# Narrow attentions: O's gathers, sums and the reciprocals' store on ScalarE's queue, and near scores first in one step of four

### Which function is being tuned?

```python
# layer 0: b=32, l=256, 16 heads of 8
q, k, v = (x @ W.T + bias, split in heads)
scores = einsum('bhqd,bhkd->bhqk', q, k) / sqrt(8) + alibi_bias_causal
out = einsum('bhqk,bhkd->bhqd', softmax(scores), v)
y = out @ Wo.T + bo
# layer 2: 16 heads of 16 (a real and an imaginary half of 8, whose products are added)
scores = (q_r @ k_r.T + q_i @ k_i.T) / sqrt(8), causal
y = (softmax(scores) @ [v_r, v_i]) @ Wo
x = layernorm(x + y)
```

### Which lines change?

TensorE: in the step `s == 1` the near scores go ahead of the first transposed scores, the second transposed scores behind the far scores, and the output projection ahead of the third. ScalarE's queue issues O's gathers (step 1 of the next batch, two by two, where before all four went at step 3), the sums (step 2) and the reciprocals' store (step 0); SyncE's queue issues them no more. The reciprocals are taken a step earlier. The store of Q and K's high part no longer waits for the low part.

```diff
             for n in SLOTS:
                 i, s, m = n // 4, n % 4, n - LAG
+                if live_quad(n) and s == 1:
+                    scores_near(n)
                 if live_quad(m):
                     scores_t(m, 0)
-                if live_quad(n):
+                if live_quad(n) and s != 1:
                     scores_near(n)
-                if live_quad(m):
+                if live_quad(m) and s != 1:
                     scores_t(m, 1)
                 if live_quad(n):
                     scores_far(n)
+                if live_quad(m) and s == 1:
+                    scores_t(m, 1)
+                if s == 1 and live_batch(i - 4):
+                    project_out(i - 4)
                 if live_quad(m):
                     scores_t(m, 2)
-                if s == 1 and live_batch(i - 4):
-                    project_out(i - 4)
...
+            def store_inv(i):
+                hold(act, inv_ready, i + 1)
+                hold(act, inv_loaded, 64 * (i - 1))
+                hold(act, inv_stored, 16 * i)
+                nc.scalar.dma_start(d_inv[i % 2], inv[i % 2][:, :]).then_inc(inv_stored, 16)
+
+            def load_sums(i):
+                hold(act, o_ready, 2 * (i + 1))
+                hold(act, inv_ready, i - 1)
+                hold(act, sums_loaded, 16 * i)
+                rows = o_raw[i % 2][:, :, :].rearrange("p g t -> p (g t)")
+                nc.scalar.dma_start(sums[i % 2][:, :], rows[D:P:32, :]).then_inc(sums_loaded, 16)
+
+            def load_o(i, heads):
+                hold(act, o_ready, 2 * (i + 1))
+                hold(act, on_ready, i - 1)
+                hold(act, oc_loaded, 64 * i)
+                rows = o_raw[i % 2][:, :, :].rearrange("p g t -> p (g t)")
+                for h in heads:
+                    first = h % HG * 4 * D
+                    nc.scalar.dma_start(o_c[i % 2][first:first + 4 * D, h // HG, :], rows[32 * h:32 * h + D, :])\
+                        .then_inc(oc_loaded, 16)
...
                 if live_quad(m):
                     exponent(m, 1)
+                if s == 1 and live_batch(i - 3):
+                    load_o(i - 3, (0, 1))
                 if s == 3 and NC == 2 and live_batch(i + 2):
                     round_qk(i + 2, 1)
                 if live_quad(m):
                     exponent(m, 2)
+                if s == 2 and live_batch(i - 2):
+                    load_sums(i - 2)
+                if s == 1 and live_batch(i - 3):
+                    load_o(i - 3, (2, 3))
+                if s == 0 and live_batch(i - 3):
+                    store_inv(i - 3)
...
-                if s == 1 and live_batch(i - 3):
+                if s == 0 and live_batch(i - 3):
                     invert(i - 3)
...
             def store_qk(j):
                 hold(sp, high_ready, NC * (j + 1))
-                hold(sp, low_ready, NC * (j + 1))
...
                 else:
                     for part, rows in ((0, high), (1, low)):
+                        if part == 1:
+                            hold(sp, low_ready, NC * (j + 1))
...
-                if s == 1 and live_batch(i - 3):
-                    store_inv(i - 3)
                 if s == 1 and live_batch(i + 1):
                     load_qk(i + 1)
                 if s == 3 and live_batch(i - 3):
                     load_inv(i - 3)
-                if s == 3 and live_batch(i - 2):
-                    load_o(i - 2)
```

More of the change, by code:

```diff
@@ L2144, in load_qk @@
                                      d_qk[j % 2][part, 1].rearrange("(t r) x -> r t x", r=32)).then_inc(qk_loaded, 16)
[L2146 to L2162, removed]
             def load_inv(i):
```

### What does the profiler show before the change?

The page is one execution under the profiler, slowest core; times in us unless marked ns, Lnnn a source line. Parts: engine busy times, 40 slices in busy tenths (PEclk is TensorE's granted clock), DMA queues, the critical chain, the costliest instruction groups (busy, mean ns, idle before and its releaser), DMA issues. The chain is left out here.

```text
span 4435.8 us, 83697 instructions
## 1 busy us (share of the span) xinstructions
PE 3972.4 (90%) x29915; PEld 3038.5 (68%) x30073; DVE 2534.8 (57%) x4316; ACT 2409.9 (54%) x5300; POOL 1229.5 (28%) x1307
## 2 busy tenths in 40 slices
PE   5999976999999999967899995999979999999968
PEld 4666633777777777634677773788858888888844
DVE  4666644555555555543555564554444677777756
ACT  3555543666666666555355554455444555555534
POOL 2222200433343333300233331000004555555400
PEclk9999987999999999988899997999988999999989
DMA  3444400000000000000677772000000000000000
GB/s 123 120 120 122 106 9 29 1 2 1 1 2 1 2 1 2 1 10 19 168 179 178 176 183 65 1 1 1 1 22 1 1 1 1 2 1 1 1 6 38
DMA packets 201335, 188.84 MB, mean 43 GB/s; under 512 B 37641, under 2 KB 196952, under 8 KB 200298
## 3 DMA queue, kind: packets, MB, share of 16 engines
q1 hardware_dynamic: 197728, 178.34, 15.7%
q10 hardware_dynamic: 3216, 5.25, 0.3%
HBM read 104.71 MB, written 63.96 MB: 38 GB/s over the span
## 5 line engine op out<-in xcount | busy, mean ns | idle before, releaser
L445 ACT ACTIVATE l1a_probs<-l1a_scores,l1a_top 128x128 f32<-128x128 f32 (+1 forms) x1024 | 423.6, 428 | 6.0 <-DVE l1a_top L488 5.9
L1942 ACT ACTIVATE l2a_pt<-l2a_s_t 128x512 f32<-128x512 f32 x384 | 229.4, 603 | 278.3 <-PE l2a_s_t L1815 278.2
L1942 ACT ACTIVATE l0a_pt<-l0a_s_t 128x512 f32<-128x512 f32 x384 | 229.8, 600 | 221.6 <-PE l0a_s_t L1815 220.1
L541 POOL TENSOR_TENSOR l1a_probs<-l1a_probs,l1a_inv 128x256 f32<-128x256 f32 x256 | 156.8, 613 | 684.2 <-DVE l1a_inv L494 684.2
L437 ACT ACTIVATE l1a_qk<-l1a_b_p 128x512 f32<-128x512 f32 x256 | 152.9, 597 | 305.6 <-PE l1a_b_p L356 305.6
L1574 POOL TENSOR_TENSOR l3a_raw<-l3a_raw,l3a_rms 128x1024 f32<-128x1024 f32 x64 | 184.7, 2905 | 392.3 <-DVE l3a_rms L1457 392.3
L2093 POOL TENSOR_SCALAR_AFFINE_SELECT l2a_pt<-l2a_pt 128x512 f32<-128x512 f32 x256 | 163.2, 638 | 377.9 <-ACT l2a_pt L1942 377.8
L543 POOL TENSOR_TENSOR l1a_probs<-l1a_probs,l1a_inv 128x512 f32<-128x512 f32 x256 | 266.1, 1040 | 0.0
L1569 POOL TENSOR_TENSOR l3a_sq<-l3a_raw 128x1024 f32<-128x1024 f32 x128 | 239.5, 1890 | 6.4 <-ACT l3a_raw L1382 6.4
L389 PE MATMUL l1a_scores<-l1a_qk 64*128 64x128 f32 (+1 forms) x2048 | 237.8, 351 | 0.0
L404 PE MATMUL l1a_b_o<-l1a_probs_t,l1a_vb 128*64 128x256 f32 (+1 forms) x2048 | 223.0, 338 | 4.0 <-DVE l1a_ot L507 3.4
(11 more groups left out here) (366 smaller groups left out, 10559.6 us busy)
## 6 DMA issues: line engine op xcount, KB each, us to landing
l2a_dqk<-l2a_qk SPq DMA_DIRECT2D x64, 512.0 KB, 4.1
l2a_qz<-l2a_dqk SPq DMA_DIRECT2D x192, 128.0 KB, 3.5
l2a_kz<-l2a_dqk SPq DMA_DIRECT2D x96, 256.0 KB, 4.4
l0a_qz<-l0a_dq SPq DMA_DIRECT2D x128, 96.0 KB
l0a_kz<-l0a_dk SPq DMA_DIRECT2D x32, 384.0 KB
l0a_dq<-l0a_qk SPq DMA_DIRECT2D x32, 256.0 KB, 2.4
l0a_dk<-l0a_qk SPq DMA_DIRECT2D x32, 256.0 KB, 2.7
l2a_o_c<-l2a_o_raw SPq DMA_DIRECT2D x128, 64.0 KB, 2.4
```

The source lines that it names most:

```text
L445: last = nc.scalar.activation(probs[n % KEPT][:, hh, cols], scores[n % 2][:, hh * BANK + cols.start:hh * BANK + cols.stop], ACT.Exp, bias= ...
L541: nc.gpsimd.tensor_tensor(kept[:, :, 0:HALF], kept[:, :, 0:HALF], scale[:, 0, :].unsqueeze(2).to_broadcast([P, 2, HALF]), ALU.mult)
L1942: nc.scalar.activation(pt[m % PT][:, u, :, :], s_t[n % 2][:, :].rearrange("p (h t) -> p h t", h=4), ACT.Exp, scale=a.scale).then_inc(exp_r ...
```

### How long did it take before?

| what | value |
|---|---|
| median of 3 runs | 4412.73 us (4411.74 to 4416.19) |
| the profiled execution | 4437.58 us, span 4435.8 us |
| granted TensorE clock, mean of the span | 0.949 |
| TensorE busy over the span | 3972.4 us (90%) |
| layer 0's attention, 60 to 300 us: TensorE / VectorE / ScalarE / GpSimd busy | 223.51 / 145.30 / 127.63 / 65.60 of 240 us, DMA share 0.43 |
| same, 300 to 520 us | 208.47 / 139.43 / 124.30 / 63.93 of 220 us, DMA share 0.45 |
| layer 2's attention, 2180 to 2420 us | 224.56 / 140.47 / 122.12 / 77.16 of 240 us, DMA share 0.75 |
| same, 2420 to 2660 us | 218.48 / 141.36 / 124.07 / 77.30 of 240 us, DMA share 0.76 |

### What was expected?

TensorE's order was taken to set the pace in both narrow attentions, its nameable lost time mostly waits for two transfers. 22 + 7 + 28 = 57 us at best, less a quarter, gave 4370 us, between 4340 and 4403.

### What happened to the run time?

New time over old: 0.9887, so faster.

The changed kernel takes 4368.62 us (median of 4, 4366.73 to 4371.88) against 4412.23 us: a ratio of 0.9887 with a 95% interval of 0.9864 to 0.9911. That is 43.6 us less.

The account below looks back on a forecast made before the run.

Parts of the forecast that it names:

- Near scores first in layer 0, expected 22 us: TensorE in layer 0: near scores ahead of the transposed ones win back about 22 of 27.7 us waiting for maxima.
- ScalarE issues the gathers in gaps, at little cost: ScalarE's queue: issuing takes about 3.4 us more per batch of 16.4 us, in gaps where it waits for TensorE anyway.
- The store 2.9 us earlier, 28 us of keys' waits back: Layer 2, SyncE's queue: Q and K's store and later loads go 2.9 us earlier, giving back 28 us.
- Seven of layer 2's 9.1 us for the maxima: TensorE in layer 2: near scores first win back 7 of the 9.1 us its weight loads wait for maxima.
- The strongest way to the other side: Q and K's store delays the maxima 1.5 us per batch, gathers delay exponentials as much: about 4440 us; slower had chance 0.08.
- a quarter: Taken from the 57 us at best, for transfers overlapping the maxima's small transfer and ScalarE's 3.4 us more issuing per batch.

### Why the time came out as predicted, and the sum did not

**The main cause.** The kernel got 43.6 us faster (4412.23 to 4368.62) because SyncE stores Q and K of layer 2 earlier, in the median 1.7 us ahead of the last matmul of a batch instead of 3.6 us behind it, so that TensorE no longer stalls for the keys: 35.1 us of waits fell to 1.9, and nearly all falls of the clock that followed them went too. Layer 2's attention went from 556.1 to 519.3 us: TensorE is idle for 19.2 us less, and busy for 17.6 us less with the same matmuls. The proof is the changed kernel with nothing but that store held back to about its old moment (half a microsecond behind it): its wait for keys was 50.1 us and it took 4434.8 us, more than the kernel before. Across eight kernels that differ in order and queues the wait follows the moment of the store: none or 1.9 us at 1.7 us ahead, 21.1 us at 1.4 behind, 35 to 37 us at 3.5 to 3.8 behind, 50.1 us at 4.1 behind.

**Near scores first in layer 0, expected 22 us: about right by itself, for a reason that was partly another, and mostly given back.** With the new order alone the kernel took 4397.8 us against 4415.9, and 25 of layer 0's 32 batches fell together from 391.5 to 369.1 us; the weight loads' wait for the maxima, 28.4 us over the layer, was down to half a microsecond. But the usual batch became only 0.50 us shorter, 12.5 us in all. The rest are long batches that went, two of them of 18.1 us with a fall of the clock. The forecast also counted a set of near scores as 0.75 us of matmuls and 0.4 us of mask; in its rows they overlap (the mask starts at 2304.17, the scores at 2304.21 for 0.75 us), so the set covers 0.8 us. In the full change the same 25 batches take 382.2 us.

**ScalarE issues the gathers in gaps, at little cost: this step failed.** The next exponential stands behind 1.40 to 1.45 us in which ScalarE's queue issues two gathers. In layer 0 of the kernel after, engine, start and length:

```profile
309.87 1.45 ACTq L2001 DMA_DIRECT2D l0a_o_c<-l0a_o_raw  x2
...
311.37 0.60 ACT L1946 ACTIVATE l0a_pt<-l0a_s_t 128x512 f32<-128x512 f32 x1 [0.99 <-DMA l0a_o_c<-l0a_o_raw]
311.47 1.40 ACTq L2001 DMA_DIRECT2D l0a_o_c<-l0a_o_raw  x2
...
313.71 0.47 PE L1815 MATMUL l0a_s_t<-l0a_qz,l0a_kz 99*128 99x512 f32 x1 [0.24 <-ACT l0a_pt L1946]
```

ScalarE stands idle for 0.99 us ahead of the exponential, the queue is taken again for 1.40 us behind it, and a step later TensorE waits for a score bank that ScalarE hasn't read. ScalarE was busy for little more than half of the stage, which told nothing of this. With the gathers back on SyncE's queue in layer 0 alone, that layer's 25 batches took 369.0 us and the kernel's ratio to before fell from 0.9887 to 0.9847 (4349.1 us): the gathers' place costs the changed kernel 13 us in layer 0.

Nearly all of that is a cost only together with the new order; the forecast had the two as independent. With the queues changed and TensorE's old order, exponentials waited 58.2 us behind the gathers, more than in the change, and yet TensorE waited only 3.3 us for exponentials (10.6 in the change) and the 25 batches took 372.4 us. So the new order is worth 22.4 us in layer 0 with the old queues and costs 9.8 us with the new ones. Moving the transfers had by itself shortened layer 0, as the maxima landed in 2.2 us instead of 2.8 and the wait for them was down to 9.8 us. The changed queues with the old order in layer 0 and the new one in layer 2 were not run.

The Trainium skill says in "DMA: Bandwidth & Descriptors", section "Issuing engines are not separate DMA queues", that transfers issued by different engines interleave on the same 16 DMA engines, so that another queue saves no more than the time of issuing. On the sharing this case agrees: issued from ScalarE's queue, a gather of layer 2 took 4.0 us to land, and 2.8 with SyncE's store of Q and K held back. On the saving it differs: SyncE's queue also lost 75.0 us of waits for the reciprocals in layer 2, which comes on top of the time of issuing.

**The store 2.9 us earlier, 28 us of keys' waits back: right in kind, with the wrong cause in front.** The store of the high parts moved by 5.3 us and that of the low ones by 4.4, because three things left SyncE's queue, the waits for the reciprocals went with them, and the high parts stopped waiting for the low ones. Which of the small ones did how much was not separated. The keys' waits fell by 33.2 us, but TensorE's idle time in the layer only by 19.2, as other waits came up in their place. The gathers, which the forecast named as what held it up, are the lesser part: with them back in front of the store it still went out 2.2 us earlier, and the kernel took 4364.7 us, as fast as with them gone (ratios 0.9884 and 0.9887).

**Seven of layer 2's 9.1 us for the maxima: missed.** They are 11.3 us now. The stall for the keys had covered the landing of the maxima: with the store held back and the keys waited for 50.1 us, the maxima's wait was 0.6 us. With the queues changed and the old order it came up as 32.4 us, and the near scores, put first, take some 21 of these away.

**The clock was left out of the sum.** In the kernel before, the granted clock was 1.00 in most of both attentions and fell to 0.50 behind some single waits, as short as 1.64 us; one behind a wait of 1.74 us in layer 0 turned a batch of 15.2 us into one of 18.1. With the keys early, 25 batches in the middle of layer 2 are at a granted clock of 1.00, against 0.97 before, and TensorE's busy time in the layer is 17.6 us less for the same matmuls. The Trainium skill says in "TensorE: Matmul & The Clock Gate", Part 1, that the gate halves the array's clock according to how busy it has been; the two levels in this trace agree. Filling layer 0's wait with matmuls thrown away took the long batches away and gained nothing (4422.7 against 4421.0 us): the usual batch of layer 0 took 15.46 us instead of 15.26.

**The strongest way to the other side did not come.** It had the maxima's transfer 1.5 us slower: its median from issue to landing went from 2.8 to 3.2 us in layer 2 and from 2.8 to 2.2 in layer 0.

**The total was near by two errors that cancel.** The terms added up to 57 us, and a quarter was taken off for crowded transfers and ScalarE's issuing, which left 43; 43.6 were measured. But layer 0 was to give 22 us and gave 5.8, and layer 2 was to give 35 us of waits and gave 19.2 of idle time, with 17.6 of TensorE's shorter busy time, most of it the higher clock's. The quarter had been taken for other reasons, so that the figure of 4370 us came out to 1.4 us is luck.

### What carries over to other kernels?

A queue that issues transfers in order delays whatever stands behind a wait or behind other issues: look for the one entry whose data the bottleneck engine waits for, note when its data is ready and when it goes out, and clear what lies between. Before a transfer goes to the queue of a computing engine, look at whether that engine's next instruction feeds the bottleneck within the time of the issue; a busy share near half doesn't say so, and the answer differed between two layers of the same code. Two parts of a change that each help alone can work against each other, so run each part without the other, and read them by stage. When a stall is removed, look at what else was landing behind it, since the next wait can be hidden in it.

### What did the runs show of the hardware that was not expected?

- A wait of TensorE of 1.74 us in layer 0 was followed by a fall of the granted clock from 1.00 to 0.50, and one of 3.3 us in layer 2 by some 10 us at 0.50, though TensorE had been busy for 11.8 of the 12 us from 2334 to 2346. The shortest wait with a fall behind it is 1.64 us, and in the second profile of the kernel before waits of 1.78 us in layer 0 and 1.89 in layer 2 had none, so the length of the wait alone did not decide it. The one of 3.3 us, in stretches of 2 us of the first profile of before (PE, PEld, DVE, ACT and POOL busy, granted clock, DMA share, GB/s):

```profile
2346.00:2348.00 2.00, 0.45 (x3) 0.24 (x2) 0.28 (x1) 1.51 (x3) 0.63 (x1) 1.00 1.13 235
2348.00:2350.00 2.00, 0.26 (x2) 0.27 (x2) 0.00 (x0) 0.06 (x1) 0.00 (x0) 0.95 0.70 114
2350.00:2352.00 2.00, 2.00 (x10) 1.76 (x10) 0.69 (x1) 0.36 (x1) 0.00 (x0) 0.50 0.80 182
...
2358.00:2360.00 2.00, 2.00 (x8) 1.77 (x8) 1.23 (x1) 0.60 (x1) 0.97 (x2) 0.50 0.21 57
2360.00:2362.00 2.00, 2.00 (x24) 1.20 (x23) 0.00 (x0) 0.32 (x1) 0.31 (x1) 0.99 0.84 185
```

- Executions of the unchanged kernel spread with these falls. In one group of 19 they ran from 4402.02 us at a mean granted clock of 0.955 to 4441.04 us at 0.947, and the slower ones mostly had the lower clock.
- In layer 0 of the changed kernel ScalarE's queue took about 1.4 us to issue two of O's gathers, and the exponential that stood behind them did not start until they were issued (at 311.37 us, when its scores had been there since 310.64).
